# Layer 2 of a two-layer graph network: ln_g folded into the weights, and the weighted one-hots made ahead of z and the adds

## What was changed

**ln_g into the weights.** With s = sign(ln_g) and m = max(|ln_g|, 1e-30), `centre` also multiplies the columns of W1 (and b1) by s, `copy_folded` multiplies the rows of the folded weight by m, and layer 2 compares with `-ln_b / m` in place of `-ln_b`. So `z = max(h * rstd, -ln_b / m)`: one instruction per step, and no L1907.

**Order.** The eight `hotw` stand directly behind the sums h, ahead of the register load, z and the adds. Nothing of what they wait for is changed (`gates_made`).

```diff
@@ weights_work: load, centre, copy_folded
+        sp.dma_start(ln_g[:, :], ins["L1_gnn_ln_g"].rearrange("(d a) -> d a", a=1)).then_inc(w_in, 16)
+        sp.dma_start(sign_g[:, :], row("L1_gnn_ln_g").to_broadcast([P, D])).then_inc(w_in, 16)
...
-        pe.wait_ge(w_in, 16 * 11)
+        pe.wait_ge(w_in, 16 * 13)
...
-        dve.wait_ge(w_in, 16 * 11)
+        dve.wait_ge(w_in, 16 * 13)
+        dve.tensor_scalar(sign_g[:, :], sign_g[:, :], 0.0, 2.0, ALU.is_ge, ALU.mult).then_inc(chain, 1)
+        dve.scalar_tensor_tensor(size_g[:, :], ln_g[:, :], -1.0, ln_g[:, :], ALU.mult, ALU.max).then_inc(chain, 1)
...
+        dve.tensor_scalar(sign_g[:, :], sign_g[:, :], -1.0, None, ALU.add).then_inc(chain, 1)
+        dve.tensor_scalar(size_g[:, :], size_g[:, :], LEAST, None, ALU.max).then_inc(chain, 1)
...
         for j in range(2):
-            dve.tensor_scalar(s.w1cd[:, j * D:(j + 1) * D], raw[:, j, :], mean[:, j:j + 1], None, ALU.subtract)
+            dve.scalar_tensor_tensor(s.w1cd[:, j * D:(j + 1) * D], raw[:, j, :], mean[:, j:j + 1], sign_g[:, :],
+                                     ALU.subtract, ALU.mult)
...
-        dve.tensor_copy(fold[:, :], m_ps[:, :, :].rearrange("p j d -> p (j d)")).then_inc(rows_done, 1)
+        dve.tensor_scalar(fold[:, :], m_ps[:, :, :].rearrange("p j d -> p (j d)"), size_g[:, 0:1], None,
+                          ALU.mult).then_inc(rows_done, 1)
@@ layer1_stage: ScalarE
-                            act.wait_ge(scaled, g * 2 - 4)
+                            act.wait_ge(z_made, g * 2 - 4)
@@ layer1_stage: VectorE, once ahead of the loop
-                dve.tensor_scalar(neg_b[:, :], neg_b[:, :], -1.0, None, ALU.mult).then_inc(negated, 1)
...
+                dve.scalar_tensor_tensor(size_g[:, :], size_g[:, :], -1.0, size_g[:, :],
+                                         ALU.mult, ALU.max).then_inc(floored, 1)
+                dve.wait_ge(floored, 1)
+                dve.tensor_scalar(size_g[:, :], size_g[:, :], LEAST, None, ALU.max).then_inc(floored, 1)
+                dve.wait_ge(floored, 2)
+                dve.reciprocal(size_g[:, :], size_g[:, :]).then_inc(floored, 1)
+                dve.wait_ge(floored, 3)
+                dve.scalar_tensor_tensor(floor_b[:, :], floor_b[:, :], -1.0, size_g[:, :],
+                                         ALU.mult, ALU.mult).then_inc(floored, 1)
@@ layer1_stage: VectorE, each slot, behind the sums h
+                    if has(g, 2):
+                        places = s.place[:, bass.ds((g - 2) * G, G)]
+                        dve.wait_ge(gates_made, g - 1)
+                        for k in range(G):
+                            last = dve.scalar_tensor_tensor(hotw[par][:, k, :], s.lane[:, :],
...
                     if has(g, 3):
                         tiles = load_values(nc, mybir.EngineType.DVE, tile_of[0:1, bass.ds((g - 3) * G, G)], TILES - 1)
                     if has(g, 2):
                         dve.wait_ge(rstd_made, g - 1)
                     for k in range(G):
                         if has(g, 2):
                             last = dve.scalar_tensor_tensor(z[par][:, k, 0:D], h[par][:, k, 0:D],
-                                                            rstd[:, par, k:k + 1], ln_g[:, :], ALU.mult, ALU.mult)
+                                                            rstd[:, par, k:k + 1], floor_b[:, :], ALU.mult, ALU.max)
                             if k % 4 == 3:
-                                last.then_inc(scaled, 1)
+                                last.then_inc(z_made, 1)
...
-                        if has(g, 2) and k % 4 == 3:
-                            half = k // 4
-                            dve.wait_ge(scaled, g * 2 + half - 3)
-                            part = z[par][:, 4 * half:4 * half + 4, 0:D]
-                            dve.tensor_tensor(part, part, spread_b, ALU.max).then_inc(z_made, 1)
```

More of the change, by code:

```diff
@@ L50 @@
 PAD = BASE | (LOW << 14)
+LEAST = 1e-30
 assert N <= LOW and BODIES * R * G == STEPS and WIDE == STEPS and REST % P == 64 and UNITS == 13
@@ L1505, in layer1_stage @@
         eg, eg1, gate = (sb(n, [P, 2, G], F32) for n in ("eg", "eg1", "gate"))
-        ln_g, neg_b, gb, eps = (
-            sb(n, [P, w], F32) for n, w in (("ln_g", D), ("neg_b", D), ("neg_gate_b", 1), ("eps1", 1)))
+        size_g, floor_b, gb, eps = (
+            sb(n, [P, w], F32) for n, w in (("size_g", D), ("floor_b", D), ("neg_gate_b", 1), ("eps1", 1)))
         efT_ps = ps("efT_ps", [P, G // 2, P], F32)
@@ L1530, in layer1_stage @@
         w_in, zeroed, steps_in, negated = sem("w1_in"), sem("zeroed1"), sem("steps1_in"), sem("negated")
+        floored = sem("floored")
         index_in = sem("index_in")
@@ L1538, in layer1_stage @@
         eg1_made, gates_made, hotw_made = sem("eg1_made"), sem("gates_made"), sem("hotw1_made")
-        scaled, z_made = sem("z_scaled"), sem("z_made")
+        z_made = sem("z_made")
         scattered, added = sem("scattered1_up"), sem("added1")
@@ L1565, in _ @@
                 row = lambda name, n: ins[name].rearrange("(a d) -> a d", a=1).to_broadcast([P, n])
-                sp.dma_start(ln_g[:, :], row("L1_gnn_ln_g", D)).then_inc(w_in, 16)
-                sp.dma_start(neg_b[:, :], row("L1_gnn_ln_b", D)).then_inc(w_in, 16)
+                sp.dma_start(size_g[:, :], row("L1_gnn_ln_g", D)).then_inc(w_in, 16)
+                sp.dma_start(floor_b[:, :], row("L1_gnn_ln_b", D)).then_inc(w_in, 16)
                 sp.dma_start(gb[:, :], row("L1_gnn_gate_b", 1)).then_inc(w_in, 16)
@@ L1874, in steps @@
                         if used(g, 3):
-                            dve.wait_ge(scaled, g * 2 - 4)
+                            dve.wait_ge(z_made, g * 2 - 4)
                             dve.wait_ge(ss_made, g * 2 - 4)
@@ L1884, in steps @@
                                               ALU.add).then_inc(pre_used, 1)
[L1885 to L1891, removed]
-                                                            rstd[:, par, k:k + 1], ln_g[:, :], ALU.mult, ALU.mult)
-                            if k % 4 == 3:
-                                last.then_inc(scaled, 1)
[L1895 to L1902, removed]
-                        if has(g, 2) and k % 4 == 3:
-                            half = k // 4
-                            dve.wait_ge(scaled, g * 2 + half - 3)
-                            part = z[par][:, 4 * half:4 * half + 4, 0:D]
-                            dve.tensor_tensor(part, part, spread_b, ALU.max).then_inc(z_made, 1)
                     if has(g, 2):
@@ L1917, in steps @@
                                 last.then_inc(hotw_made, 1)
+                    if has(g, 3):
+                        tiles = load_values(nc, mybir.EngineType.DVE, tile_of[0:1, bass.ds((g - 3) * G, G)], TILES - 1)
+                    if has(g, 2):
+                        dve.wait_ge(rstd_made, g - 1)
+                    for k in range(G):
+                        if has(g, 2):
+                            last = dve.scalar_tensor_tensor(z[par][:, k, 0:D], h[par][:, k, 0:D],
+                                                            rstd[:, par, k:k + 1], floor_b[:, :], ALU.mult, ALU.max)
+                            if k % 4 == 3:
+                                last.then_inc(z_made, 1)
+                        if has(g, 3):
+                            third, at = slot[k]
+                            if at == 0:
+                                dve.wait_ge(scattered, g * 3 + third - 8)
+                            dve.wait_ge(added, (g - 3) * G + k + 1)
+                            place = acc[:, bass.ds(tiles[k], 1), 0:W]
+                            dve.tensor_tensor(place, place, out[:, third:third + 1, at:at + W],
+                                              ALU.add).then_inc(added, 1)
                     if has(g, 1):
```

18 lines of the change are left out of this document (10 added, 8 removed).

## What the kernel has to compute

```python
h = concat(x[src], x[dst], edge_features) @ W1 + b1
h = (h - mean(h)) * rsqrt(var(h) + 1e-5) * ln_g + ln_b
h = relu(h)
messages = (h @ W2 + b2) * sigmoid(edge_features @ gate_w + gate_b)
agg = segment_sum(messages, dst)
gi = agg @ W_ih.T + b_ih;  gh = x @ W_hh.T + b_hh     # a GRU cell on (agg, x) follows
```

## The kernel as it stood

| | us |
|---|---|
| three runs | 5134.09, 5176.93, 5184.84 |
| median | 5176.93 |
| the profiled execution, span | 5142.6 |
| VectorE busy in it | 4015.9 (78%) |
| TensorE busy | 3506.5 (68%) |
| GpSimd busy | 3316.3 (64%) |
| ScalarE busy | 2380.6 (46%) |
| mean granted TensorE clock | 0.794 |

### Profiler output for the unedited kernel

How to read it: one execution, slowest core, us unless ns; L and a number is a source line. 1 busy time by engine, 2 the same in 40 slices (tenths; PEclk the granted TensorE clock), 3 DMA queues, 4 the chain that set the end, 5 groups by cost and what they waited for, 6 DMA issues and landing times. The chain is left out here.

```text
span 5142.6 us, 108062 instructions
## 1 busy us (share of the span) xinstructions
PE 3506.5 (68%) x20734; PEld 3121.8 (61%) x20735; DVE 4015.9 (78%) x15806; ACT 2380.6 (46%) x6569; POOL 3316.3 (64%) x3375
## 2 busy tenths in 40 slices
PE   5543666666666666666547877777777777777776
PEld 4432555656665565655547767666666666666665
DVE  8995677777777777777758988877877877877876
ACT  2211233333333333333336665665665655665654
POOL 0004777777777777777747777666666666666661
PEclk9655677776767777678868898888889888898887
DMA  3113445555555554555444444333333333333331
GB/s 105 45 35 92 130 139 145 145 142 145 145 142 144 146 145 142 143 144 145 142 107 106 108 110 105 97 96 98 94 96 100 96 92 100 95 95 100 98 94 40
DMA packets 597657, 576.83 MB, mean 112 GB/s; under 512 B 320530, under 2 KB 462744, under 8 KB 597312
## 3 DMA queue, kind: packets, MB, share of 16 engines
q0 software_dynamic: 133952, 329.07, 23.6%
q1 hardware_dynamic: 463360, 244.62, 17.8%
HBM read 536.53 MB, written 43.09 MB: 113 GB/s over the span
## 5 line engine op out<-in xcount | busy, mean ns | idle before, releaser
L1662 POOL DMA_INDIRECT crows<-c,gather_index x1664 | 1666.9, 1002 | 738.8 <-issue 469.7
L1187 POOL DMA_INDIRECT bxrows<-bx,gather_index x1664 | 1620.0, 974 | 507.5 <-issue 506.0
L1222 PE MATMUL scattered<-bxrows,hotw 128*128 128x129 f32 x3328 | 695.2, 378 | 552.7 <-DVE hotw L1385 552.0
L1222 PEld LDWEIGHTS scattered<-bxrows,hotw 128*128 128x128 f32 x3328 | 604.7, 272 | 634.5 <-DVE acc L1382 553.9
L1710 PE MATMUL scattered<-z,hotw 128*128 128x129 f32 x3328 | 560.1, 336 | 503.3 <-DVE hotw L1912 503.2
L1710 PEld LDWEIGHTS scattered<-z,hotw 128*128 128x128 f32 x3328 | 518.3, 242 | 534.8 <-issue 489.5
L1891 DVE SCALAR_TENSOR_TENSOR z<-h,rstd,ln_g 128x128 f32<-128x128 f32 x1664 | 577.6, 347 | 237.8 <-issue 237.5
L1212 PE MATMUL pre<-near,hotT 128*128 x3328 | 595.1, 352 | 211.2 <-DVE h L1360 177.8
L1695 PE MATMUL pre<-w1e,efT 128*128 128x129 f32 x3328 | 691.6, 291 | 66.8 <-DVE h L1883 34.0
L1382 DVE TENSOR_TENSOR acc<-acc,scattered 128x129 f32 x1664 | 471.2, 283 | 326.2 <-ACT mask L1293 320.6
L1212 PEld LDWEIGHTS pre<-near,hotT 128*128 128x128 f32 x3328 | 558.1, 260 | 261.2 <-issue 257.9
(11 more groups left out here) (268 smaller groups left out, 5599.5 us busy)
## 6 DMA issues: line engine op xcount, KB each, us to landing
spread<-place_rows SPq DMA_DIRECT2D x416, 256.0 KB, 3.5
ef<-in_edge_attr SPq DMA_DIRECT2D x1664, 32.0 KB
bxrows<-bx,gather_index POOLq DMA_INDIRECT x1664
crows<-c,gather_index POOLq DMA_INDIRECT x1664
x_turned<-x1T SPq DMA_DIRECT2D x98, 64.0 KB
g_xT<-x_turned SPq DMA_DIRECT2D x98, 64.0 KB
x_a<-in_x SPq DMA_DIRECT2D x97, 64.0 KB
x_b<-in_x SPq DMA_DIRECT2D x97, 64.0 KB
```

The lines of the kernel that those rows point to most:

```text
L1187: pool.indirect_dma_start(out=bx[q][:, k, 0:2 * D], out_offset=None, in_=s.bx[:, :], in_offset=bass.IndirectOffsetOnAxis(ap=s.index[:, g * ...
L1222: last = nc.tensor.matmul(out[:, k // 2, k % 2, 0:W], hotw[v % 2][:, k, :], bx[v][:, k, D:D + W], start=True, stop=True)
L1662: pool.indirect_dma_start(out=crows[q][:, k, 0:D], out_offset=None, in_=s.c[:, :], in_offset=bass.IndirectOffsetOnAxis(ap=s.index[:, g * G ...
```

## Forecast, written ahead of the run

VectorE's 48.0 us bodies were taken to bound most of layer 2, then GpSimd: first gather at 2646.6 plus 1, 1664 x 1.290, 10 for waits, 3 to the last h, 58 to the end: 4865, plus 34: 4900 us; range 4840 to 4985.

## Measured

Run time went down by 5.8%.

The changed kernel takes 4852.74 us in the median (4847.75 to 4883.38, four runs) against 5178.77 us before (5134.09 to 5184.84). The ratio is 0.9422 (95% interval 0.9368 to 0.9477), 326 us less. Predicted were 4900 us.

What follows compares the result with a forecast made beforehand.

Steps and rivals of the forecast that it cites:

- GpSimd's pace rules after the change: Layer 2's loop: VectorE's body falls to 39.4 us, below GpSimd's 41.9, so the gathers set the pace; chance 0.70.
- The gathers' price: Layer 2: 985 ns a gather plus 305 ns of issue, 1.290 us; ends 1.280 and 1.308.
- The reason for 985 ns: Layer 2's gathers: 1003 ns before, some lengthened beside L1907; without it 985, nearer to layer 1's 975.
- VectorE's 39.4 us: VectorE's own rolled body in layer 2: 48.0 - 4.8 - 3.8 = 39.4 us, ends 38.2 and 43.2.
- L1907's 4.8 us: Layer 2 on VectorE: dropping L1907 saves 8 x 0.60 = 4.8 us a body.
- The cover's 3.8: Layer 2 on VectorE: hotw ahead of the register load hides it, saving 3.8 of 5.0 us a body.
- nearly all one gap of 3.60 us where the rolled loop jumps back: VectorE in layer 2: 3.8 us a body idle in issue ahead of h, nearly all this gap.
- 1.2 us for the first slot: VectorE, first slot behind the loop's jump: the load starts late, so about 1.2 us a body stays uncovered.
- The bare rest of a slot: VectorE's register load: if the sequencer can be only five instructions ahead, 0.5 us a slot stays uncovered.
- The 34 us added at the end: Whole kernel: the profiled execution lay 34 us below the runs' median, so 34 were added to 4865.
- TensorE did not become the bound: Rival, layer 2: TensorE at a granted clock of 0.74 takes 46.2 us a body, total 5105 us; chance 0.07.
- VectorE stays the bound: Rival, layer 2: load not covered or the jump's gap grows, body 43.2 us, total 4979 us; chance 0.15.

Runs made afterwards that it cites:

- The kernel before in the good place: The kernel before with 203 semaphore increments put once ahead of layer 2's loop, so the loop stands elsewhere in VectorE's stream: 4945.45 us.
- the move alone: The kernel before with hotw moved behind the sums h, L1907 kept: 5006.58 us.
- the bad place: Where the kernel before has layer 2's loop, modulo 256 instructions; the fold alone, taken there by 53 semaphore increments ahead of the loop: 4978.08 us.
- without gathers: Layer 2's gathers left out beyond the first four groups (wrong sums): the change 4503.01 us, the fold alone 4674.81, the kernel before 5091.04, the move alone 5013.53.
- the halves: Each half of the change run by itself: the fold alone, 4874.06 us, and the move alone, 5006.58 us.
- the fold alone: The changed kernel with hotw back in its old place behind the adds, L1907 still gone: 4874.06 us.

## Looking back

### Why the prediction was right, and where not

*GpSimd's pace rules after the change.* Right, and the main thing. The gathers' price was set at 1.290 us with its issue; it is (1183.7 + 367.0) / 1204 = 1.288. Of the waits for which 10 us were put in, the profile names 4.3 over the layer. The row that shows both over the whole layer, and the last sums h:

```profile
L1675 POOL DMA_INDIRECT crows<-c,gather_index x1664: 940/944/3365, 2649.3 to 4790.4; - x185
...
4795.00 1.36 DVE L1903 TENSOR_TENSOR h<-pre,crows 128x387 f32<-128x387 f32 x3 [3.56 <-DMA crows<-c,gather_index]
```

From 2649.3 to 4790.4 + 0.9 = 4791.3, predicted 4804. The last h starts 3.7 us behind (predicted 3), and from there to the end are 57.2 us (predicted 58). In its own terms the sum was 4865 and the profile is 4852.2: 278 us less was forecast from one profile, and 290 is the difference of the two profiles.

*The reason for 985 ns was wrong.* The prediction put the long gathers, 1003 ns in the mean, down to L1907 beside them. The kernel before in the good place has every L1907 and gathers of 983 ns (the row above), and the move alone has 982 in the whole of layer 2. From 3160 to 4200 us the four kernels with L1907 have means of 1002, 984, 983 and 976 ns, those without it 970 to 987. So L1907's presence is not enough for 1003; what sets the mean within these bounds is open, and that 985 came so near is luck. What the Trainium skill ("GPSIMD Engine Reference", section Key points) states of the shared SBUF interfaces is not refuted by this, but it doesn't give this price: by it alone the prediction had 1.308 us a gather, and 1.288 were measured with z and hotw still there.

*VectorE's 39.4 us* failed as a term: it is 34.2. L1907's 4.8 us were right (48.0 to 43.2 in the bad place; 43.2 to 38.0 in the good one, where the second figure is without gathers). The cover's 3.8 was right where the loop ended up (38.0 to 34.2); in the old place it brought 3.3. What was missing is the step that the prediction took for fixed, "nearly all one gap of 3.60 us where the rolled loop jumps back": it kept the gap and added 1.2 us for the first slot. Both went, 4.8 us of the 5.2 that were missed, with the loop's new place. As the gathers hid the difference, the time shows nothing of this error. It would have shown if the forecast had been of one half: the expectations for the halves, made with the same sum, missed by 56 and by 77 us.

*The bare rest of a slot.* From the five instructions seen ahead in the trace 0.5 us a slot would have stayed bare. The trace shows 0.0 ahead of z in 1205 instructions, so five is not a limit. In the slot shown above the sequencer was further ahead:

```profile
L57 DVEq TENSOR_LOAD <-step_rows x1: 1828/1828/1828, 3517.6 to 3517.6; - x1
...
L1909 DVEq FUSED_REGOPS  x8: 57/57/57, 3516.4 to 3517.3; - x8
L1909 DVE SCALAR_TENSOR_TENSOR hotw<-lane,places,gate x8: 337/341/355, 3517.4 to 3519.3; 128x128 f32<-128x128 f32 x8
```

The last of the eight was handed out at about 3517.3, the engine started the first at 3517.4, and the load ran from 3517.6 to 3519.4, so seven or eight were ahead. The queue of eight of the Trainium skill ("Advanced Engine Details and Errata", section Engine Queue Depths) agrees.

*The 34 us added at the end* had no ground. The profiled executions fall into two groups some 35 us apart, and they differ ahead of layer 1's first gather, which starts at 472.9 to 474.7 us in eight of the fourteen profiles and at 508.8 to 510.3 in the other six. Those gathers in the changed kernel's first profile and in its second one (first and last start in us), and a wait in the sort of the second one:

```profile
L1199 POOL DMA_INDIRECT bxrows<-bx,gather_index x1664: 942/946/1187, 474.2 to 2601.6; - x185
...
L1199 POOL DMA_INDIRECT bxrows<-bx,gather_index x1664: 942/946/1184, 509.6 to 2635.1; - x185
...
DVE keys_odd L309 <- ACT lower_halves L372: 43.4, 2, 43.2
```

474.2 against 509.6 us. VectorE once waits 43.2 us for ScalarE's L372 there, at most 7.8 us in the first profile; why, no run shows. Both profiles that are compared here are of the earlier group. By their times, three of the four runs of before are of the later one (5176.93 to 5184.84, against 5134.09) and one of the four of the change (4883.38, against 4847.75 to 4854.01). So some 35 us of the 326 between the medians come from the groups, and what the change does in layer 2 is worth about 290. Whether a kernel can favour a group, no run shows. Adding the distance of a median to a sum from one profile was a bet on the group; the range held it.

*The rivals.* TensorE did not become the bound. Its granted clock rose to 0.92 to 1.00 with shorter waits, as the argument against that rival had it. "VectorE stays the bound" is what the fold does in the bad place: 4978 us, forecast 4979 for other reasons, so that these two agree is luck.

*Once-only parts.* Layer 2's first gather moved from 2646.6 to 2649.3 us, 2.7 against 1 forecast.

### What to carry to other kernels

Price each engine's own pace per turn of the loop and not only the one that rules: when the sum is capped by another engine, a missing term of 5 us a body leaves no mark, and parts that look worthless beside each other (here any third of three steps) are each worth 140 to 200 us alone. A fixed idle time at a rolled loop's jump, with packets on the instruction queue in every turn, is worth a try of its own: instructions ahead of the loop can take it away (203 did here, and 53 brought it on; no other number was tried). Put a register load behind a row of instructions that are already handed out, not behind a wait.

### What the runs showed of the hardware

- The same loop of 289 instructions costs VectorE 4.8 us more a turn, and about five instruction packets of 8 KB, in one place of its stream than 203 instructions further on. The loop of 273 does the same by place: 6 packets in the stretch, or 132. The Trainium skill ("Runtime: NRT & Kernel Launch", section Instruction fetch mechanics) says that instructions come in blocks of 256, that only two are held, and that a taken branch out of them waits for a fetch. The packets agree. By the count in the compiled program both loops lie within two such blocks in either place, so the rule as it is worded doesn't say which place is bad. That is open; only two places of each loop were run.
- The cost of a bad place varies from turn to turn. Without gathers, the bodies of the kernel before take from 46.0 to 48.3 us and those of the move alone from 44.5 to 46.8; in the good place the change has 34.21 to 34.24 and the fold alone 37.93 to 37.97.
- VectorE's sequencer handed out all eight hotw ahead of the engine (the last at 3517.3 us, the first started at 3517.4) and did a 1.83 us register load under them without a gap.
